# Plain products for the first pair of a Strassen-style gated-scan and FFN layer, stored weight sums for later pairs

**Profile.** The page is one execution under the profiler, slowest core; times in us unless marked ns, Lnnn a source line. Parts: engine busy times, 40 slices in busy tenths (PEclk is TensorE's granted clock), DMA queues, the critical chain, the costliest instruction groups (busy, mean ns, idle before and its releaser), DMA issues.

```text
span 2864.0 us, 42980 instructions; the slowest of 8 cores (2833.2 to 2864.0 us)
## 1 busy us (share of the span) xinstructions
PE 2622.3 (92%) x11747; PEld 1167.3 (41%) x11984; DVE 1877.4 (66%) x2654; ACT 908.2 (32%) x1487; POOL 938.3 (33%) x783
## 2 busy tenths in 40 slices
PE   5869989899999987988988999999999999899999
PEld 2324434344444432433433444444444444344444
DVE  0458697756778569645783568785667856853553
ACT  2235313125211132522541442312521114332441
POOL 3004363413211234345563323341321123433334
PEclk9979999999999998999998999999999999999999
DMA  9958989653344575488659545465343355349118
GB/s 159 199 201 194 214 205 226 205 170 110 125 129 129 197 174 152 130 233 208 162 131 272 166 133 151 155 183 177 107 128 129 123 189 164 119 131 252 56 58 252
DMA packets 216311, 472.67 MB, mean 165 GB/s; under 512 B 19984, under 2 KB 56848, under 8 KB 215568
## 3 DMA queue, kind: packets, MB, share of 16 engines
q1 hardware_dynamic: 185248, 413.27, 45.5%
q0 software_dynamic: 30832, 56.63, 12.9%
HBM read 391.71 MB, written 134.74 MB: 184 GB/s over the span
## 4 chain that ended last, share of the span: by engine, by line
PE 61%; DVE 15%; DMA 10%; issue 7%; POOL 3%; ACT 2%; SPq 2%; DVEq 1%; POOLq 0%; ACTq 0%
PE pb L312 60%; DVE ring L666 3%; DVE e L666 2%; DVE s L666 2%; DMA y<-s 2%; DMA f_d<-dw_d 2%; DMA c_x<-s 1%; DMA s<-c_x 1%; DVE hfa L666 1%; DMA c_w<-e 1%; PE pb L350 1%; DVE xn2b L666 1%; DMA ring<-dw_fgu 1%; DVE s L903 1%; DMA ring<-dw_fd 1%
## 5 line engine op out<-in xcount | busy, mean ns | idle before, releaser
L312 PE MATMUL pb<-u,ring 128*128 128x512 bf16 x4390 | 997.9, 381 | 48.4 <-DVE ring L666 18.7
L312 PEld LDWEIGHTS pb<-u,ring 128*128 128x128 bf16 x4480 | 437.1, 98 | 587.9 <-issue 73.8
L666 DVE TENSOR_TENSOR s<-pb,s 128x512 f32<-128x512 f32 x608 | 412.0, 688 | 333.2 <-PE pb L312 291.2
L312 PE MATMUL pb<-xn,ring 128*128 128x512 bf16 x1756 | 389.7, 380 | 23.4 <-DVE xn L666 18.0
L312 PE MATMUL pb<-xn2a,ring 128*128 128x512 bf16 x1319 | 312.0, 393 | 51.5 <-DVE s L666 36.0
L666 DVE TENSOR_TENSOR ring<-ring 128x1024 bf16<-128x1024 bf16 (+1 forms) x360 | 340.2, 948 | 26.3 <-DVE e L666 2.9
L1430 POOL TENSOR_TENSOR s<-s 128x512 f32<-128x512 f32 x144 | 188.5, 1310 | 476.5 <-ACT s L1131 241.2
L1129 ACT ACTIVATE s<-pb 128x512 f32<-128x512 f32 x320 | 189.4, 596 | 449.2 <-PE pb L312 417.0
L312 PE MATMUL pb<-xn2b,ring 128*128 128x512 bf16 x1316 | 298.3, 382 | 16.0 <-DVE s L666 8.7
L1430 POOL TENSOR_TENSOR ch<-s 128x512 bf16<-128x512 f32 x96 | 142.1, 1487 | 505.5 <-DVE s L666 442.2
L312 PEld LDWEIGHTS pb<-xn,ring 128*128 128x128 bf16 x1792 | 175.1, 98 | 236.2 <-issue 27.8
(11 more groups left out here) (126 smaller groups left out, 2283.8 us busy)
## 6 DMA issues: line engine op xcount, KB each, us to landing
s<-c_x SPq DMA_DIRECT2D x146, 256.0 KB, 6.0
ring<-cw_bc SPq DMA_DIRECT2D x48, 768.0 KB, 4.2
c_x<-s SPq DMA_DIRECT2D x128, 256.0 KB, 5.3
ring<-cw_o SPq DMA_DIRECT2D x32, 768.0 KB, 5.6
ring<-cw_bc SPq DMA_DIRECT2D x48, 512.0 KB, 4.5
e<-x SPq DMA_DIRECT2D x86, 256.0 KB, 4.7
ring<-cw_a SPq DMA_DIRECT2D x24, 768.0 KB, 4.1
ring<-cw_fgu SPq DMA_DIRECT2D x24, 768.0 KB, 4.4
```

Of the source, the lines that this page charges most:

```text
L312: return t.matmul(out, lhsT, rhs, start=start, stop=stop, skip_group_check=True)
L666: return v.tensor_tensor(out, a, b, op)
```

**Starting point.**

- time, median of 3 runs: 2865.21 us (2864.91 to 2868.99)
- the profiled execution's own time: 2865.59 us
- its span, slowest core: 2864.0 us (cores 2833.2 to 2864.0)
- PE busy: 2622.3 us (92%), 11747 matmuls in the records
- PE weight loads: 1167.3 us (41%), 11984
- VectorE busy: 1877.4 us (66%)
- ScalarE busy: 908.2 us (32%)
- GpSimd busy: 938.3 us (33%)
- DMA moved: 472.67 MB, mean 165 GB/s
- HBM read, written: 391.71 MB, 134.74 MB

**Reference program.**

```python
x = L0_attn_x                      # (8, 4096, 1024), one row of 8 per core
h = layernorm(x)
# block 1, residual inside is h
xn = h * rsqrt(mean(h*h) + 1e-6) * norm_w
u = (xn @ in_w.T + in_b) * sigmoid(xn @ gate_w.T + gate_b)      # 1024 -> 2048
b = u @ b_w.T + b_b;  c = u @ c_w.T + c_b;  d = u @ d_w.T + d_b # 2048 -> 2048
hs = scan(h_t = a * h_{t-1} + b_t)                               # along tokens
x = x + h + (c * hs + d) @ out_w.T + out_b                       # 2048 -> 1024
# block 2
z = layernorm(x)
x = x + (silu(z @ wg.T) * (z @ wu.T)) @ wd.T    # wg, wu (3072, 1024), wd (1024, 3072), int32 / 127
```

**Patch.** Pair 0's A, BC and O run as eight plain products of halves, straight from the four quarters, into seven PSUM banks in turn, with evictions of their own. VectorE still forms S1 to S4 in A and BC, and S1, S3 are stored as before. The fold stores the four quarters of the O weights; pair 0's O loads them, forms the sums and stores S1 and S3. Pair 1 forms S2 and S4 as before and stores them, for A, BC and the first half of FGU; pairs 2 and 3 load all seven blocks of these and form none (`full`). The rest below is cut to its core; semaphore counts that only shift are left out.

```diff
-          "FGU": dram("cw_fgu", [12, P, 5, 1024], BF16, "Internal"),
+          "FGU": dram("cw_fgu", [12, P, 7, 1024], BF16, "Internal"),
...
+    c_o21 = dram("c_o21", [8, P, 1024], BF16, "Internal")
...
+    RC = [(r, c) for r in range(2) for c in range(2)]
+    A_ORDER = ([(q, r, c) for c in range(2) for q in range(2) for r in range(2)]
+               + [(q, r, c) for q in range(2, 8) for r, c in RC])
...
+            pairs_of = st in ("A", "BC") or st == "FGU" and h == 0
+            late, full = pairs_of and seen[st, idx] == 2, pairs_of and seen[st, idx] > 2
...
 # TensorE
         def weights(u, sub):
             d = units[u]
             if not d["asm"]:
-                t.wait_ge(m_w[u % 2][sub], 16 * (d["n_ld"] + 1))
+                t.wait_ge(m_w[u % 2][sub], 16 * d["ld1"] if sub else 16 * (d["n_ld"] + 1))
+                if d["full"] and sub == 0:
+                    t.wait_ge(m_w[u % 2][1], 16 * d["ld1"])
...
+        def plain_out(o, first, last, pairs):
+            at_ = out_at[o]
+            if first and at_ >= 7:
+                plain_read(t, *outs[at_ - 7])
+            for n, (w, x) in enumerate(pairs):
+                y = mm(pb[at_ % 7][:], w, x, first and n == 0, last and n == len(pairs) - 1)
+            if last:
+                y.then_inc(p_pl, 1)
+
+        def halves(u, r, c, src, n_k, m=None):
+            res = []
+            for kh in range(2):
+                w = STG[:, u % 2] if (r, kh) == (1, 0) else blk(u, (0, 1, None, 6)[2 * r + kh])
+                w = w if m is None else w[:, 512 * m:512 * (m + 1)]
+                res += [(w[:, 128 * k:128 * (k + 1)], src[:, k, ((0, 3), (1, 5))[kh][c]])
+                        for k in range(n_k)]
+            return res
+
+        def plain_a(u0):
+            for q, r, c in A_ORDER:
+                if (r, c) == (0, 0):
+                    weights(u0 + q, 0)
+                if q == 0 and r == 0:
+                    t.wait_ge(v_xs, 8 * (c + 1))
+                for m in range(2):
+                    plain_out(("A", q, r, c, m), True, True, halves(u0 + q, r, c, XN, 4, m))
+
+        def plain_bc(ph, u0):
+            for i in range(16):
+                weights(u0 + i, 0)
+                for j, (r, c) in enumerate(RC):
+                    if i == 0 and r == 0:
+                        plain_read(t, "A", 7, 1, c, 1)
+                    plain_out(("BC", i, r, c, i % 2), True, True, halves(u0 + i, r, c, U, 8))
+                    for pos in ((0, 1), (2, 3), (4, 5), (6,))[j]:
+                        ln1_pe(*ln1_slot(ph, i), pos)
...
 # VectorE
+        def plain_a(u0):
+            for n, (q, r, c) in enumerate(A_ORDER):
+                plain_done(v, "A", q, r, c, 1)
+                plain_read(v, "A", q, r, c, 0)
...
+                v.scalar_tensor_tensor(U[:, q, UPOS[r][c]], pb[out_at["A", q, r, c, 1] % 7][:],
+                                       s_bias[:, 8 * r + q:8 * r + q + 1], S[:, n % 6],
+                                       ALU.add, ALU.mult).then_inc(v_pl, 1)
+                if (q, r, c) == (1, 1, 0) or q >= 1 and (r, c) == (1, 1):
+                    assemble(u0 + q + c)
...
             def sums_od(s):
-                tt(o[:, 3], a21, o[:, 0], ALU.add).then_inc(v_ods, 1)
-                tt(o[:, 4], o[:, 1], a21, ALU.subtract).then_inc(v_ods, 1)
...
-                tt(f_o[:, 3], a21, a22, ALU.add).then_inc(v_os, 1)
-                tt(f_o[:, 4], a11, a21, ALU.subtract).then_inc(v_os, 1)
+                v.tensor_copy(f_o[:, 3], f_out[:, 0:8, 512 + 128 * q:640 + 128 * q]).then_inc(v_os, 1)
...
 # GpSimd, raw(u): quarters of a first use
-            g_.dma_start(STG[:, u % 2, 0:sz], src[:, 2]).then_inc(m_raw[u % 2], 16)
-            g_.dma_start(blk(u, 6), src[:, 3]).then_inc(m_raw[u % 2], 16)
+            g_.dma_start(blk(u, 6), a22).then_inc(m_raw[u % 2], 16)
+            if o and o["plain"]:
+                g_.wait_ge(p_pl, o["done"])
+            g_.dma_start(STG[:, u % 2, 0:sz], a21).then_inc(m_raw[u % 2], 16)
...
 # SyncE
+            if d["full"] and sub:
+                c = slice(4, 7)
+                q_.dma_start(blk(u, 6), cw[d["st"]][d["idx"]][:, 0]).then_inc(m_w[u % 2][1], 16)
...
+            if d["late"]:
+                q_.wait_ge(v_re, 2 * d["n_re"] + 2)
+                q_.dma_start(dst[:, 5:7], src[:, 5:7]).then_inc(m_save[u % 2], 16)
+                return
```

More of the change, by code:

```diff
@@ L190, in build_nc, with plain_read, plain_done @@
     g_zs = sem("g_zs")
+    RC = [(r, c) for r in range(2) for c in range(2)]
+    A_ORDER = ([(q, r, c) for c in range(2) for q in range(2) for r in range(2)]
+               + [(q, r, c) for q in range(2, 8) for r, c in RC])
+    outs = ([("A", q, r, c, m) for q, r, c in A_ORDER for m in range(2)]
+            + [("BC", i, r, c, i % 2) for i in range(16) for r, c in RC]
+            + [("O", i, r, c, 1) for i in range(4) for r, c in RC])
+    out_at = {o: t for t, o in enumerate(outs)}
+    n_by = {"a": 0, "v": 0}
+    read_by = []
+    for o in outs:
+        e = "v" if o[4] else "a"
+        n_by[e] += 1
+        read_by.append((e, n_by[e]))
+    def plain_read(e, *o):
+        k, n = read_by[out_at[o]]
+        e.wait_ge(a_pl if k == "a" else v_pl, n)
+    def plain_done(e, *o):
+        e.wait_ge(p_pl, out_at[o] + 1)
     phases = []
@@ L203, in build_nc @@
     n_ld = [0, 0]
+    n_ld1 = [0, 0]
+    seen = {}
     n_asm = n_re = 0
@@ L211, in build_nc @@
         per = 2 if st in ("A", "FGU") else 1
-        for i in range(4 if st == "O" else n_u * per * len(ps)):
+        plain = ps[0] == 0 and st in ("A", "BC", "O")
+        for i in range(0 if plain else 4 if st == "O" else n_u * per * len(ps)):
             mqs.append((st, n_of[st]))
@@ L215, in build_nc @@
         for i in range(n_u):
-            asm = st != "O" and ps[0] == 0
+            asm = ps[0] == 0
+            ts = [t for t, o in enumerate(outs) if o[:2] == (st, i // 2 if st == "O" else i)]
+            half = 1 + max(t for t in ts if outs[t][2] == 0) if plain else 0
+            done = 1 + max(ts) if plain else 0
             idx = {"FGU": 6 * h + i, "FD": 4 * h + i}.get(st, i)
@@ L225, in build_nc @@
             else:
-                n_re += 1
-                n_ld[(len(units) - 1) % 2] += 1
-    n_sv, n_st = [0, 0], [0, 0]
+                n_re += 0 if full else 1
+                n_ld[par] += 1
+                n_ld1[par] += 2 if full else 1
+            units[-1].update(late=late, full=full, ld1=n_ld1[par])
+    n_sv, n_st, n_kp = [0, 0], [0, 0], [0, 0]
     for u, d in enumerate(units):
@@ L232, in build_nc @@
             n_sv[u % 2] += 1
-            n_st[u % 2] += 2 if d["z"] else 1
-        d["saves"], d["stores"] = n_sv[u % 2], n_st[u % 2]
+            n_st[u % 2] += 0 if d["st"] == "O" else 2 if d["z"] else 1
+        n_kp[u % 2] += 1 if d["asm"] or d["late"] else 0
+        d["saves"], d["stores"], d["kept"] = n_sv[u % 2], n_st[u % 2], n_kp[u % 2]
     ph_of = {(st, ps[0], h): i for i, (st, ps, h, _, _) in enumerate(phases)}
     saved_by = {(d["st"], d["idx"]): (u % 2, d) for u, d in enumerate(units) if d["asm"]}
+    late_by = {(d["st"], d["idx"]): (u % 2, d) for u, d in enumerate(units) if d["late"]}
     def ln1_slot(ph, step):
@@ L276, in consumed @@
         d = units[u]
+        if d["plain"]:
+            e.wait_ge(p_pl, d["done"] if sub else d["half"])
+            return
         e.wait_ge(p_pos[6 if sub else 3], d["last"] + 1)
@@ L345, in summed @@
                     t.wait_ge(v_asm, 5 * d["n_asm"] + n)
-            elif pos in (2, 5):
+            elif pos in (2, 5) and not d["full"]:
                 t.wait_ge(v_re, 2 * d["n_re"] + (1 if pos == 2 else 2))
@@ L357, in stage_two @@
                     step = len(ps) * i + j
-                    if i == 0:
-                        t.wait_ge(v_xn if st == "A" else v_z, 4 * (p + 1))
+                    if i == 0 and st == "A":
+                        t.wait_ge(v_xn, 4 * p)
+                        if p == 1:
+                            plain_read(t, "O", 3, 1, 1, 1)
+                    elif i == 0:
+                        t.wait_ge(v_z, 4 * (p + 1))
                     src = XN2[p % 2] if st == "FGU" else XN
@@ L379, in stage_two, with plain_o @@
                             ln1_pe(*ln1_slot(ph, step), pos)
+        def plain_out(o, first, last, pairs):
[31 more added lines that the diff above has]
+                        ln1_pe(*ln1_slot(ph, i), pos)
+        def plain_o(u0):
+            for i in range(4):
+                for w in range(2):
+                    weights(u0 + 2 * i + w, 0)
+                for w in (0, 1) if i == 0 else (None,):
+                    for r, c in RC:
+                        if w == 1 and r == 0:
+                            plain_read(t, "BC", 15, 1, c, 1)
+                        pairs = []
+                        if w != 1:
+                            pairs += halves(u0 + 2 * i, r, c, U, 8)
+                        if w != 0:
+                            pairs += halves(u0 + 2 * i + 1, r, c, CH, 8)
```

(112 more changed lines are left out.)

316 lines of the change are left out of this document (218 added, 98 removed).

**Effect.** The edit cost 2.7% of the run time.

| | before | after |
|---|---|---|
| time, median | 2868.99 us (on the chip of the comparison) | 2946.61 us |
| ratio to before | | 1.027, 95% interval 1.0254 to 1.0287 |
| span of the profiled execution, slowest core | 2864.0 us | 2945.1 us |
| median of the 8 core spans | 2853.5 us | 2931.5 us |
| VectorE busy | 1877.4 us | 1651.5 us |

The change makes the kernel 2.7% slower, about 78 us. Here and in the experiments a median can hold runs in which a die was disturbed, and the ratio leaves these out.

A forecast was written before the change was run, and what follows sets the result against it. TensorE was taken to bound the kernel where the change acts. The first pair's 56 - 17 - 19 - 3 = 17 us longer, less 10 us in later pairs, gave +7 us, 2872 us, range 2845 to 2896.

The forecast's parts named there:

- More matmuls, 56 us: First pair's three stages: eight plain products for seven, 1792 to 2048 matmuls, 256 x 0.220 = 56 us more of TensorE.
- An earlier start, 17 us back: Ahead of first pair's gate/in: TensorE's 18.0 us idle for moving sums of x's second half mostly goes, 17 us saved.
- a lighter fold: Fold ahead of the first pair: loses eight pairs of sums and a fifth of its stores, 3 us saved.
- Waits for VectorE in b/c, 19 us back: First pair's b/c: TensorE's waits of 11.5 us for weight sums and 8.1 us for scratch tiles mostly go, 19 us saved.
- No new wait: First pair: its sum, 56 - 17 - 19 - 3 = 17 us longer, holds no term for weights arriving late.
- the way to a worse result: Weights arrive late, since A21 can be loaded only after the unit two before is consumed; no time given, slower 0.50 overall.
- Later pairs, 10 us back: Pairs three and four load S2 and S4; lighter VectorE cuts ring (7.8 us) and scan-tile (7.0 us) waits, 10 us saved.
- start and first pair together were forecast 17 us longer: Fold and first pair: matmuls added less start, b/c waits and fold, 56 - 17 - 19 - 3 = 17 us longer.

**Why the prediction was wrong.**

The kernel was forecast 7 us slower, at 2872 us, in a range of 2845 to 2896, and came out at 2946.61 us, a ratio of 1.027 (1.0254 to 1.0287). The main cause of the loss is not the eighth product but weights that TensorE waits for in the first pair: GpSimd issues the loads, the quarter A21 last of all, too late for the wait ahead of a unit's first matmul (a unit is the block of weights that one slot of the two-slot weight ring holds). With the loads issued in time, by three edits, and the same 2048 matmuls, the first pair took 461.2 us instead of 530.4, and the kernel 2885.76 us instead of 2946.61.

- **More matmuls, 56 us: held.** The step was 256 more matmuls at 0.220 us. With the loads issued in time the first pair takes 461.2 us against 431.5 before, 29.7 us more: 56 less what it no longer loses to waits for VectorE.
- **An earlier start, 17 us back, and a lighter fold (the start-up stage that multiplies out_w by d_w), 3 us back: held.** The first pair begins at 182.0 us and not at 202.8, 20.8 us earlier, because plain products need no sums of the moving tensor and begin with the first chunk. On the slowest cores the idle time ahead of gate/in went from 18.0 us to 1.05, and the fold ended 2.3 us earlier.
- **Waits for VectorE in b/c, 19 us back: held.** On the slowest core the waits for ring sums and for tiles behind the scans are gone. With the loads issued in time, 56 - 29.7 = 26 us came back; the waits of TensorE inside the first pair before add up to 25.3 us, of which the step had counted 19.
- **No new wait: this step failed.** The text named weights that arrive late, through A21's slot, as the way to a worse result, but put no time on it and left it out of the sum. It cost 69 us (530.4 - 461.2). On the slowest core after the change 62.1 us were waits for A21, against 8.8 us of waits for loads with the loads issued in time; and TensorE was busy for 465.6 us of the first pair, at a mean granted clock of 0.94, against 451.5 at 1.00, so that some 14 us were matmuls at the lower clock behind the waits. A part of the price could be worked out from the change. In the out stage a group of two units gives its staging slots free only at its end, and the next group waits for both of its A21 before its first matmul, so each change of group costs the issue and the landing of these loads, 8.2 to 9.4 us on the slowest core. TensorE reads A21 only 15.6 us after such a restart; a wait of its own for A21, placed there, might hide most of this, which no run tried.
- **What the text missed in the diff:** in b/c the change issues the loads behind two steps of the layer norm, where the kernel before had issued them ahead of both. The norm waits for VectorE, and the load into ring blocks that were free at 414.7 us was issued at 428.65 us. Putting the loads first, on top of two more slots for A21, took 34 us off the first pair.
- **Three parts of the 69 us.** Two more slots for A21 took 24.6 us off the first pair (530.4 to 505.8), the loads ahead of the norm 34.2 (to 471.6), and running the first group of the out stage by rows, so that its ring blocks come free at its middle, 10.4 (to 461.2). They were applied in this order, and each alone could be worth another amount.
- **Not the DMA engines.** In b/c their busy share was 0.77 after the change, with TensorE waiting, and 0.87 with the loads issued in time, with TensorE busy for 254.94 of 258 us. A21 then even took longer to land, with medians of 12.3 and 14.0 us against 5.9.
- **Later pairs, 10 us back: missed.** Loading S2 and S4 took away 10.4 us of waits for VectorE in the third and fourth pair of the slowest core, but 10.7 us of waits for the stored blocks came, ahead of the fourth pair's gate/in and of the gate/up behind it. So the extra loads did not fall only where TensorE was not waiting for DMA, as the text had it. With the stored sums taken out these waits were gone and the kernel took 2948.28 us, no different from 2946.61.

In short, start and first pair together were forecast 17 us longer and came out 78 us longer; with the loads issued in time they are 8.9 us longer. The arithmetic of matmuls, start and VectorE waits was right or a little too cautious; the missing term was the time for which TensorE waits for weights. Even with the weights in time the change does not pay: 2885.76 us is a ratio of 1.0078 (1.001 to 1.0146). Seven products with their waits took 431.5 us and eight without them take 461.2, and the earlier start gives back 20.8 of the 29.7. The FFN of the first two pairs then also took 557.6 us against 551.8 before, and why stays open.

**What to carry to other kernels.**

When an operand that used to be read once, early, by VectorE becomes one that TensorE reads through its whole unit, its buffer is held longer; work out when the buffer is freed, when the reload is issued (with what stands ahead of it on the issuing engine) and when it is needed, and compare with the time to landing in the profile. Where two units are consumed together, a ring of two is a single buffer. Look also at where the wait stands: one wait for all loads of a unit makes the last load late even when it is read only half a unit later. And when a run removes matmuls and the time hardly moves, as here 256 matmuls for 20 us, look for loads issued late before blaming bandwidth: the share of the DMA engines in b/c was lower while TensorE waited (0.77) than when it did not (0.87).

**What was not expected of the hardware.**

- Loads of the same 256 KB of A21 took from 4.5 to 14.3 us from issue to landing within one stretch of b/c after the change (396 to 550 us, median 10.3; over the whole stage the median was 5.9), while the DMA engines were on average 0.77 busy over the stage; in the out stage, from 590 us on, 3.3 to 7.0 us, median 5.2. In the kernel before, where GpSimd issues the three loads of a unit within 1.2 us, their medians in b/c were 7.7, 9.5 and 11.4 us, in the order of issue, so the last one issued mostly decides when the unit can start.
- An idle stretch of 8 to 9 us costs more than itself: behind a gap of 9.23 us the granted clock was 0.50 for 5 us, and behind one of 8.20 us 16 matmuls took 5.41 us instead of 3.62. Behind a gap of 4.22 us in b/c, 16 matmuls took 6.04 us at a granted clock of 0.59.
